# Pixel norm over pairs of neighbouring PSUM banks (1,024 columns) with three pairs of result banks and two sum banks

**Profiler page.** How to read it: one execution, slowest core, us unless ns; L and a number is a source line. 1 busy time by engine, 2 the same in 40 slices (tenths; PEclk the granted TensorE clock), 3 DMA queues, 4 the chain that set the end, 5 groups by cost and what they waited for, 6 DMA issues and landing times. The chain is left out here.

```text
span 6494.8 us, 148845 instructions
## 1 busy us (share of the span) xinstructions
PE 5258.6 (81%) x62782; PEld 3182.7 (49%) x62782; DVE 3344.6 (51%) x4638; ACT 3604.7 (56%) x6044; POOL 262.1 (4%) x37
## 2 busy tenths in 40 slices
PE   3887987888898788788788798679999996668576
PEld 2672763664574475467277276323333332246322
DVE  6657566665756656666665756520000002566565
ACT  2646556465555655555564645556666665345343
POOL 0000000000000000000000000000000000000000
PEclk9998999999899999899899899889999998789799
DMA  2110110110110110101011011100000000020000
GB/s 84 45 57 31 60 57 31 60 49 10 60 60 28 60 60 27 60 31 57 35 56 57 31 60 57 34 1 2 2 2 2 2 2 1 1 31 4 1 1 15
DMA packets 47335, 215.58 MB, mean 33 GB/s; under 512 B 38112, under 2 KB 40352, under 8 KB 41120
## 3 DMA queue, kind: packets, MB, share of 16 engines
q1 hardware_dynamic: 46560, 204.39, 8.5%
HBM read 198.66 MB, written 6.98 MB: 32 GB/s over the span
## 5 line engine op out<-in xcount | busy, mean ns | idle before, releaser
L1015 ACT ACTIVATE E<-att_ps 128x512 f32<-128x512 f32 x1278 | 750.3, 593 | 343.3 <-PE att_ps L966 343.1
L361 PE MATMUL PS<-SQ,tab 128*128 128x512 f32 x1280 | 742.1, 668 | 190.8 <-ACT SQ L522 98.0
L461 PE MATMUL PS<-tab,TT 96*128 96x128 f32 x4096 | 791.2, 274 | 0.0
L460 PE MATMUL PS<-Z,conv_now 128*128 128x128 f32 x4096 | 790.0, 274 | 0.0
L460 PEld LDWEIGHTS PS<-Z,conv_now 128*128 128x128 f32 x4096 | 650.5, 190 | 200.2 <-issue 192.5
L978 PE MATMUL att_ps<-E,XB 64*64 64x512 f32 x5112 | 719.1, 603 | 24.3 <-ACT E L1015 17.9
L966 PE MATMUL att_ps<-queries,XP 64*64 64x512 f32 x5112 | 718.9, 592 | 24.3 <-issue 11.6
L585 DVE SCALAR_TENSOR_TENSOR Z<-PS,vecs_now,RS 128x512 f32<-128x512 f32 x640 | 478.6, 748 | 501.4 <-ACT RS L526 500.1
L461 PEld LDWEIGHTS PS<-tab,TT 96*128 96x128 f32 x4096 | 619.9, 191 | 0.0
L522 ACT ACTIVATE SQ<-PS,vecs_now 128x512 f32<-128x512 f32 x640 | 434.2, 681 | 255.0 <-PE PS L461 204.9
L295 ACT COPY Y<-PS 128x288 f32<-128x288 f32 x64 | 44.8, 700 | 863.5 <-PE PS L421 863.5
(11 more groups left out here) (246 smaller groups left out, 7223.5 us busy)
## 6 DMA issues: line engine op xcount, KB each, us to landing
WS<-in_spec SPq DMA_DIRECT2D x32, 4608.0 KB, 14.5
ZW<-in_pix SPq DMA_DIRECT2D x9, 4096.0 KB, 13.4
tpr<-in_tokprm SPq DMA_DIRECT2D x1, 2939.0 KB, 9.5
att<-XP SPq DMA_DIRECT2D x9, 256.0 KB, 4.0
mha_v<-att SPq DMA_DIRECT2D x8, 288.0 KB, 9.6
result<-H SPq DMA_DIRECT2D x1, 2240.0 KB, 12.0
hid<-in_txt SPq DMA_DIRECT2D x4, 308.0 KB, 3.8
hid<-TT SPq DMA_DIRECT2D x64, 16.0 KB
```

The source lines that it names most:

```text
L361: pe.matmul(PS[:, YB + v % VB, :], t("mean"), SQ[:, v % YB, :], start=True, stop=True).then_inc(var_done, 1)
L460: pe.matmul(block, conv[:, :], pixels(ZT, c)[:, HBLK * k:HBLK * k + HBLK, :], start=True, stop=False)
L461: mm = pe.matmul(block, TT[0:HBLK * KRI, g, 4 * j + k, :], table, start=False, stop=True)
L1015: act.activation(E[:, j % 4, :], ps[:, j % 4, :], ACT.Exp, accum_out=SUM[:, j, bass.ds(n, 1)]).then_inc(weighed, 1)
```

**Timings so far.**

| | us |
|---|---|
| median of 3 runs (lowest, highest) | 6503.56 (6496.85, 6507.25) |
| the profiled execution's own time | 6496.62 |
| its span in the trace | 6494.8 |
| TensorE matmul busy | 5258.6 (81%) |
| ScalarE (ACT) busy | 3604.7 (56%) |
| VectorE (DVE) busy | 3344.6 (51%) |
| mean granted TensorE clock, share of full speed | 0.931 |

**Task.**

```python
h = layer_norm(x @ fc0_w + fc0_b, ln0_g, ln0_b)        # x: 64 images, 64 x 64 pixels, 3 channels -> 32
h = jnp.transpose(h, (0, 3, 1, 2))
for i in range(4):
    x1 = spectral_conv(h, w1, w2)                       # rfft2, 12 x 12 modes mixed, irfft2
    x2 = jnp.einsum('bchw,oc->bohw', h, conv_w[i]) + conv_b[i][None, :, None, None]
    h = layer_norm(jnp.transpose(x1 + x2, (0, 2, 3, 1)), ln_g[i], ln_b[i])   # over the 32 channels of a pixel
    if i < 3:
        h = gelu(h)
    h = jnp.transpose(h, (0, 3, 1, 2))
h = gelu(jnp.transpose(h, (0, 2, 3, 1)) @ fc1_w + fc1_b)
h = gelu(h @ fc2_w + fc2_b) @ fc3_w + fc3_b
```

**Change tried.** ScalarE's squares, roots and half squares, and DVE's scaling and final correction, work on two neighbouring banks (1,024 columns) in one instruction. The 16 chunks become eight pairs. Three pairs of banks hold results (six banks instead of five), two banks hold sums (instead of three). TensorE makes a pair of chunks, then the two sums of the pair before; DVE's L588 stays at 512 columns, and the final correction is applied in the same turn instead of one chunk later. The places of the half-tile operations are set anew.

```diff
...
     with ExitStack() as ctx:
         sb = lambda name, shape: ctx.enter_context(nc.sbuf_tensor(name, shape, F32))
         sem = lambda name: ctx.enter_context(nc.semaphore(name))
-        YB, VB = 5, 3
-        LAG = 2
+        YP, VB = 3, 2
         Z = sb("Z", [P, TILES, PIX])
         ZW = sb("ZW", [P, TILES, PIX])
         WS = sb("WS", [P, MODES * MODES, 2 * CH])
...
         YT = U[:, :, :, :].rearrange("p b c k -> p (b c k)")[:, 0:MODES * OCT * 32].rearrange("p (y b x) -> p y b x", b=OCT, x=32)
         T = sb("T", [P, TILES, SIDE, MODES, 2])
         TT = sb("TT", [P, TILES, N_HBLK, P])
-        SQ = sb("SQ", [P, YB, CHUNK])
-        RS = sb("RS", [P, YB, CHUNK])
+        SQ = sb("SQ", [P, 2 * YP, CHUNK])
+        RS = sb("RS", [P, 4, CHUNK])
         conv = sb("conv_now", [P, P])
         vecs = sb("vecs_now", [P, 4])
         epsb = sb("epsb", [P, 2])
...
              "mix_kept mix_kept_other y_turned t_mm t_kept t_kept_other tt_mm tt_kept_even tt_kept_odd "
              "fc1_mm fc1_act fc2_mm fc2_act fc3_mm fc3_kept out_sent text_sent").split())
         NCH = TILES * CHUNKS
+        NP = NCH // 2
         NM = TILES * CHUNKS
         NO = NM // 2
         OUT_DMAS = TILES * TILE_IMG
...
             v, g, j = c // (TILES * JN), c // JN % TILES, c % JN
             return rows_of(A[g])[:, 16 * j:16 * j + 16, WIDE * v:WIDE * v + WIDE]
 
-
-
-        FINISH_AT = (12, 12, NCH + LAG - 1, NCH + LAG - 1)
-        TURN_AT = (10, 10, NCH, NCH)
+        def two(A, p):
+
+            v, g, j = p // JN, p // (JN // 2) % TILES, p % (JN // 2)
+            return rows_of(A[g])[:, 32 * j:32 * j + 32, WIDE * v:WIDE * v + WIDE]
+
+        banks = lambda p: PS[:, 2 * (p % YP):2 * (p % YP) + 2, :].rearrange("p k n -> p (k n)")
+        squares = lambda p: SQ[:, 2 * (p % YP):2 * (p % YP) + 2, :].rearrange("p k n -> p (k n)")
+        roots = lambda p: RS[:, 2 * (p % 2):2 * (p % 2) + 2, :].rearrange("p k n -> p (k n)")
+        sums = PS[:, 2 * YP:2 * YP + VB, :].rearrange("p k n -> p (k n)")
+
+
+
+        FINISH_AT = (6, 6, NP, NP)
+        TURN_AT = (5, 5, NP - 1, NP - 1)
         half_of = lambda A, k: rows_of(A[k % TILES])[:, :, WIDE * (k // TILES):WIDE * (k // TILES) + WIDE]
         HALVES = len(TURN_AT)
         ZT, ZWT = [Z[:, g, :] for g in range(TILES)], [ZW[:, g, :] for g in range(TILES)]
...
         def _(pe):
             def norm(n, make):
 
-                for c in range(NCH + LAG):
-                    if c < NCH:
-                        if c >= YB:
-                            pe.wait_ge(scaled, n * NCH + c - YB + 1)
-                        make(c).then_inc(y_done, 1)
-                    if c >= LAG:
-                        v = c - LAG
-                        if v >= VB:
-                            pe.wait_ge(corrected, n * NCH + v - VB + 1)
-                        pe.wait_ge(sq_done, n * NCH + v + 1)
-                        pe.matmul(PS[:, YB + v % VB, :], t("mean"), SQ[:, v % YB, :], start=True, stop=True).then_inc(var_done, 1)
+                for p in range(NP + 1):
+                    if p < NP:
+                        if p >= YP:
+                            pe.wait_ge(scaled, n * NP + p - YP + 1)
+                        make(2 * p)
+                        make(2 * p + 1).then_inc(y_done, 1)
+                    if p >= 1:
+                        pe.wait_ge(sq_done, n * NP + p)
+                        for v in (2 * p - 2, 2 * p - 1):
+                            if v >= VB:
+                                pe.wait_ge(corrected, n * NCH + v - VB + 1)
+                            pe.matmul(PS[:, 2 * YP + v % VB, :], t("mean"), SQ[:, v % (2 * YP), :], start=True, stop=True).then_inc(var_done, 1)
 
             def first(octet):
                 def make(c):
                     pe.wait_ge(pix_split, octet * NCH + c + 1)
-                    return pe.matmul(PS[:, c % YB, :], fc0c[:, :], pixels(PIXELS, c), start=True, stop=True)
+                    return pe.matmul(PS[:, c % (2 * YP), :], fc0c[:, :], pixels(PIXELS, c), start=True, stop=True)
                 return make
 
             def layer_step(it, n):
...
                                 mm.then_inc(u_mm, 1)
 
                 pe.wait_ge(turned, it * HALVES + TILES)
-                pe.wait_ge(scaled, n * NCH)
+                pe.wait_ge(scaled, n * NP)
                 pe.wait_ge(corrected, n * NCH)
                 pe.sem_inc(passed, 1)
                 for group in range(GROUPS):
...
 
                 def both(c):
 
-                    if c < YB:
+                    if c < 2 * YP:
                         bank_kept(c)
-                    if LAG <= c < LAG + VB:
-                        bank_kept(YB + c - LAG)
+                    if 2 <= c < 2 + VB:
+                        bank_kept(2 * YP + c - 2)
                     v, g, j = c // (TILES * JN), c // JN % TILES, c % JN
                     table = t("iw")[0:HBLK * KRI, :].rearrange("p (h w) -> p h w", w=SIDE)[:, :, WIDE * v:WIDE * v + WIDE]
                     for k in range(4):
-                        block = PS[:, c % YB, P * k:P * k + P]
+                        block = PS[:, c % (2 * YP), P * k:P * k + P]
                         pe.matmul(block, conv[:, :], pixels(ZT, c)[:, HBLK * k:HBLK * k + HBLK, :], start=True, stop=False)
                         mm = pe.matmul(block, TT[0:HBLK * KRI, g, 4 * j + k, :], table, start=False, stop=True)
                     return mm
...
                 norm(octet * NORMS, first(octet))
                 with pe.Fori(0, LAYERS) as layer:
                     layer_step(octet * LAYERS + layer, octet * NORMS + 1 + layer)
-                pe.wait_ge(norm_done, (octet + 1) * (NORMS * NCH))
+                pe.wait_ge(norm_done, (octet + 1) * (NORMS * NP))
                 mlp(octet)
 
         @block.scalar
...
             def norm(n, func):
 
                 def finish(k):
-                    act.wait_ge(norm_done, n * NCH + JN * (k + 1))
+                    act.wait_ge(norm_done, n * NP + JN // 2 * (k + 1))
                     act.activation(half_of(ZT, k), half_of(ZT, k), func, bias=vecs[:, 2:3], scale=vecs[:, 1:2]).then_inc(z_done, 1)
 
                 act.wait_ge(vecs_ready, n + 1)
-                for c in range(NCH + LAG):
-                    if c < NCH:
-                        act.wait_ge(y_done, n * NCH + c + 1)
-                        if c >= YB:
-                            act.wait_ge(norm_done, n * NCH + c - YB + 1)
-                        act.activation(SQ[:, c % YB, :], PS[:, c % YB, :], ACT.Square, bias=vecs[:, 0:1]).then_inc(sq_done, 1)
-                    if c >= LAG:
-                        v = c - LAG
-                        act.wait_ge(var_done, n * NCH + v + 1)
-                        act.activation(RS[:, v % YB, :], PS[:, YB + v % VB, :], ACT.Abs_reciprocal_sqrt, bias=epsb[:, 0:1]).then_inc(root_done, 1)
-                        act.wait_ge(root_done, n * NCH + v + 1)
-                        act.activation(SQ[:, v % YB, :], RS[:, v % YB, :], ACT.Square, bias=epsb[:, 1:2], scale=0.5 ** 0.5).then_inc(half_square_done, 1)
+                for p in range(NP + 1):
+                    if p < NP:
+                        act.wait_ge(y_done, n * NP + p + 1)
+                        if p >= YP:
+                            act.wait_ge(norm_done, n * NP + p - YP + 1)
+                        act.activation(squares(p), banks(p), ACT.Square, bias=vecs[:, 0:1]).then_inc(sq_done, 1)
+                    if p >= 1:
+                        v = p - 1
+                        act.wait_ge(var_done, n * NCH + 2 * v + 2)
+                        act.activation(roots(v), sums, ACT.Abs_reciprocal_sqrt, bias=epsb[:, 0:1]).then_inc(root_done, 1)
+                        act.wait_ge(root_done, n * NP + v + 1)
+                        act.activation(squares(v), roots(v), ACT.Square, bias=epsb[:, 1:2], scale=0.5 ** 0.5).then_inc(half_square_done, 1)
                     for k in range(HALVES):
-                        if FINISH_AT[k] == c and func is not None:
+                        if FINISH_AT[k] == p and func is not None:
                             finish(k)
 
             def layer_step(it, n, func):
...
                     dve.wait_ge(z_done, it * HALVES + k + 1)
                     dve.transpose(half_of(ZWT, k), half_of(ZT, k)).then_inc(turned, 1)
 
-                for c in range(NCH + 1):
-                    if c < NCH:
-                        dve.wait_ge(root_done, n * NCH + c + 1)
-                        dve.scalar_tensor_tensor(out=pixels(ZT, c), in0=of_bank(PS[:, c % YB, :]), scalar=vecs[:, 0:1],
-                                                 in1=of_bank(RS[:, c % YB, :]), op0=ALU.add, op1=ALU.mult).then_inc(scaled, 1)
-                        dve.wait_ge(half_square_done, n * NCH + c + 1)
-                        dve.scalar_tensor_tensor(out=SQ[:, c % YB, :], in0=PS[:, YB + c % VB, :], scalar=LN_EPS,
```

(19 more changed lines are left out.)

**After the run.** The edit cost 4.9% of the run time.

| | before | after |
|---|---|---|
| median, us | 6505.41 | 6824.32 |
| lowest to highest, us | 6496.85 to 6510.08 | 6821.21 to 6833.93 |
| the profiled execution's own time, us | 6496.62 | 6833.93 |
| its span, us | 6494.8 | 6831.7 |
| mean granted TensorE clock, share of full speed | 0.931 | 0.901 |

The ratio is 1.0493, 95% interval 1.048 to 1.0506: 4.9% slower, 319 us. The prediction was 6675 us, 6590 to 6745; the direction was right, and the loss was nearly twice the forecast.

A forecast was written before the change was run, and what follows sets the result against it. TensorE was taken to set the pace mid-norm, and the loop through one pair of sum banks to cost where nothing hides it: 56, 32 and 84 us, 172 on 6503.6, thus 6675 us, 6590 to 6745 eight times in ten.

The forecast's parts named there:

- The middle of a layer's norm stays as it is: Middle of a layer's norm: 3.5 us of eight-fold matmuls just hide the loop's 3.4, so a pair stays at 5.3 us.
- A wide ScalarE operation takes 1.11 us and a wide DVE one 1.28: Paired 1,024-column operations: 1.11 us on ScalarE, where two of 512 take about 1.36, and 1.28 on DVE.
- The loop through the sums: With one pair of sum banks: about 3.4 us from last sum to next pair, plus two 0.85 us sums, 5.1 a pair.
- First norms: Each octet's first norm: 3.8 us a pair becomes 5.1; less what half-tile work hides, 7 us, times 8: 56 us.
- What the half-tile work hides: First norms: a part of the added loop time, deducted without its own figure to get 7 us a norm.
- Ends with GELU: Ends of norms with GELU, partly behind the halves' activation: 3.5 us slower each, times 24: 84 us.
- Ends of the last layers: End of a last layer's norm: 8.1 us becomes 12 with two loops and a final one; 4 us, times 8: 32.
- The strongest way to a faster kernel: First norms and ends: loop closes faster, fixed costs saved count, some 40 us, for 6464 us; faster by over 0.2%: 0.07.
- the loop would not fit behind the 3.5 us of matmuls in the layers: Other risk, in the layers: loop longer than 3.5 us, 0.2 us in each of 256 pairs, about 50 us more.

**Why the prediction had the direction right and the size wrong.**

The main cause of the 4.9% is the closed round trip through the only pair of sum banks. Opening it in the octets' first norms (two pairs of sum banks) and at the ends of the other norms (the last sums put in free result banks), with all 1,024-column operations kept, brought the time from 1.0493 to 1.0104 times the kernel before. The loop cost more than forecast because TensorE waits in every turn of it, and does the sums at half its clock.

- "The middle of a layer's norm stays as it is": right. The sums of neighbouring pairs are 5.29 us apart after, twice 2.65, at full clock.
- "A wide ScalarE operation takes 1.11 us and a wide DVE one 1.28": right for the square and the root (1.110 and 1.114) and the scaling (1.283); the half square took 1.150. The Trainium skill, page "ScalarE: Activation LUTs", section "What ACT_TABLE_LOAD costs", gives an activation with a pointer bias about 280 ns and 0.833 ns a column; an estimate of 1.13 us at 1,024 columns, and this trace has 1.11. The saving was real and bought no time, as the loop was longer than either engine's work wherever the matmuls did not hide it.
- "The loop through the sums (sum, root, scaling, correction, next sum in the same bank) takes 5.1 us a pair": this is the step that failed, in the term of the sums, two of 0.85 us. They took 3.78 us, since the granted clock in a first norm was 0.50, that is 1.2 GHz, where the kernel before had 0.93 over eight us of one; the turn was 6.90 us. TensorE stood idle in every turn while it waited for a correction. With fc0 matmuls repeated six times to fill that time, the clock was 1.00, the sums took 1.98 us and the turn 5.10 us. That is the forecast's own number, in part by luck: the way from the end of the sums to the next sums was put at 3.4 us, where its terms add to 3.25 and it measured 3.12, and two sums were put at 1.7, where three in 2.74 us make 1.8 for two and full clock gave 1.98. The durations had been taken from a stretch where TensorE was never idle, and put into one where the change itself makes it idle. The Trainium skill, page "TensorE: Matmul & The Clock Gate", section "A second HAM failure mode: psum-queue depth-cycling", tells of a kernel in which cycling through PSUM banks leaves TensorE short idle times between groups of matmuls, and its clock swings between half and full. This trace has the short idle times (2.27 us a turn) and the half clock, but in the turns of a first norm the clock did not swing: it stayed at 0.50.
- First norms, forecast 7 us each and 56 in all: 15.6 us in the norm looked at and 125 in all (16.7 in the mean of the eight octets). Every turn was 1.8 us longer than forecast. That was nearly the whole miss: with the fc0 matmuls repeated, so with turns of 5.10 us, a first norm and its layer took 8.3 us more than before in the mean of the eight octets, near the 7 forecast. What the half-tile work hides was judged about right.
- Ends with GELU, forecast 3.5 us each and 84 in all: 7.3 us and 175 in all. The last transpose came 6 us later, of which the last sums at half clock are 1.9; the next layer's first matmuls then ran at 0.62 of full clock, 3.87 us instead of 2.42 in the norm looked at, so the idle end slowed the stage behind it as well. Half-tile activations hid nothing of the last turn, which begins after them.
- Ends of the last layers, forecast 4 us each and 32 in all: 3.8 us and 30 in all. In the norm looked at the last sums had the full clock (1.98 us), and the sum came out; they did in five of the eight octets.
- The strongest way to a faster kernel, that the fixed costs saved count in full where ScalarE or DVE sets the pace: did not happen, as the loop was longer than either engine's work in all those places. With two pairs of sum banks in the first norms it still came to 4.21 us a pair, more than the 3.82 of two chunks with narrow operations.
- That the loop would not fit behind the 3.5 us of matmuls in the layers: did not happen.

That six result banks and two sum banks would cost nothing without pairs was expected before it was run, and was wrong. The kernel before with six result and two sum banks, one chunk at a time, took 1.0112 times as long: with one sum less ahead, TensorE idled 3.98 us instead of 2.43 while ScalarE did two half tiles, the clock fell, and two sums took 3.97 us; in the kernel before only one sum there was at half clock (2.07 us).

What stays open is the last 1.0%, 68 us by ratio. In the traces, the kernel with both openings takes 2.5 us more than the kernel before in a norm with GELU and its layer, and 1.4 in a first norm and its layer. At the ends of the norms with GELU the last transpose is 2 us later than before even with the loop open (19.5 against 17.5 us), which fits two wide operations in a row in place of narrow ones; how the rest splits into width, clock and bank split was not tried.

**What to carry to other kernels.**

Widening an operation to two banks makes the pair the unit in which banks are handed back: count how many such units each producer has, and where it is one, add up the whole round trip and compare it with what hides it in each stage, the starts and ends too. Take a duration for TensorE only from rows at the granted clock that the changed stage will have: a change that makes it wait can double every matmul in the wait's loop, and in the stage behind it. If one buffer of a stage runs out only at the end of a loop, look for a buffer that nobody needs any more.

**What the runs showed of the hardware.**

- Work added to an idle TensorE made the kernel faster: ten needless matmuls a pair took the time from 1.0493 to 1.0396 times the kernel before, as the clock went from 0.50 to 1.00 and two sums from 3.78 to 1.98 us.
- The length of the last idle time did not settle the clock. In the changed kernel the last pair's sums of every last layer's norm stood behind 3.12 us of idle time; they took 1.98 us in five octets, and 2.41, 3.00 and 3.65 us in the other three. Behind 7.83 us they took 3.39 to 3.78.
- In the narrow kernel with two sum banks, an idle time of 3.98 us was followed by 0.55 of the full clock over the next 6 us. In the kernel before, behind 2.43 us idle, one sum ran at full speed (1.12 us), and the next, behind another 0.79 us, took 2.07. No run shows a threshold.
